# A ring of twelve buffers for the message windows of a graph network, requested thirteen blocks ahead in the third layer

## The chip, the cores and the metric

One NeuronCore of a Trainium2 chip runs the whole program. The metric is the device time of one execution in microseconds. Five engines run their own instruction streams and meet on semaphores: TensorE (PE), VectorE (DVE), ScalarE (ACT), GpSimd (POOL) and SyncE (SP). SP issues most of the transfers, POOL the gathers and some loads; 16 DMA engines carry them.

## What is computed

A layer norm and a ReLU ahead of three graph layers, batch norm and ReLU between them, and a log softmax at the end, added to the input. All is float32. There are 100,000 nodes with 128 channels and 25,000 edges sorted by their target; the hidden width is 256. Cut to what matters:

```python
def mean_agg(x, src, dst, n):
    msg_sum = segment_sum(x[src], dst, num_segments=n)
    cnt = segment_sum(ones((src.shape[0], 1)), dst, num_segments=n)
    return msg_sum / maximum(cnt, 1.0)

def sage_conv(x, src, dst, Wl, bl, Wr):
    return mean_agg(x, src, dst, x.shape[0]) @ Wl.T + bl + x @ Wr.T

h = maximum(layernorm(x), 0.0)
h = relu(batch_norm(sage_conv(h, src, dst, Wl0, bl0, Wr0), gamma0, beta0))   # 128 -> 256
h = relu(batch_norm(sage_conv(h, src, dst, Wl1, bl1, Wr1), gamma1, beta1))   # 256 -> 256
h = sage_conv(h, src, dst, Wl2, bl2, Wr2)                                    # 256 -> 128
return x + log_softmax(h)
```

## The kernel before

Nodes are taken in 391 blocks of 256 (two nodes on each of 128 partitions), edges in 98 pairs of 128-row tiles. A layer has two pipelines that run together. The edge pipeline gathers the source rows of a pair of tiles (POOL, L624), transposes and multiplies them by Wl (PE), scales them by one over the count, and SP stores them as rows of messages to DRAM (`y`, L516), in the edges' order. The node pipeline loads the rows of two blocks at a time (`rows_in`, L458) and, for each block, a window of 128 message rows from `y` that begins at the block's first edge (`win`, L539). DVE builds a 0/1 matrix that says which message row goes to which node (`select`, `sel`, L1127). PE transposes the block's rows (L723), ACT copies them out with batch norm and ReLU (`n_hT`, L852), and PE adds sel x window (L742) and rows x Wr (L769) in PSUM (`ps_z`).

In the third layer a block then goes through the softmax: DVE adds the bias (`logits`, L1163) and takes the maximum (`top`, L1170), ACT takes the exponentials (L882) and the logarithm (L891), DVE subtracts (`soft_shifts`, L1177) and adds x (`final`, L1186, two instructions a block, into `z_sb`). POOL loads the x rows of two blocks into `x_in` (L458 by way of L648), SP stores two blocks of results (`out_dram`, L458).

What sets the order is written out by hand: each engine runs a list of stages, each with an offset. In its step n an engine runs each stage of its list for block n + offset (`Stage.run`, L364). The steps of different engines are not tied to each other but by semaphores. In the third layer SP's list is `load_rows` at 10 (even blocks only, two at a time), `load_window` at WINDOW[2] = 8, and `store_blocks` at 0 (even blocks only). DVE's is `select` at 5, `soft_shifts` at 0, `logits` at 3, `final` at 0, `top` at 3. PE transposes at 5 and multiplies at 4. POOL's `load_x` stands at 5. Edge stages run every fourth step; their offsets are counted from STORE (L334), which contains WINDOW. `messages_stored` (L518) has SP wait until the messages that a window may need have landed in `y`.

The rings of buffers are six blocks deep: a window is requested when the product that read its buffer six blocks earlier is done (`after(sp, n.prod, i, U)`, L537). A store of two blocks waits for the `final` of the second one (L543), and the load of x for a pair of blocks waits for the `final` of the pair before it in those slots (L646). `apart` (L408) chooses between two forms of the program by the data; here it takes the `Else` branch, where edge and node stages share one list with a loop body of twelve steps.

Of the kernel before, what the change touches and what calls it, by code (L numbers as in the profile page):

```python
# [12 lines left out]
P = 128  # L13
# [4 lines left out]
def gnn_kernel(nc, x, src, dst, Wl0, bl0, Wr0, gamma0, beta0, Wl1, bl1, Wr1, gamma1, beta1, Wl2, bl2, Wr2, out):  # L18
# [11 lines left out]
    GROUPS = -(-(BLOCKS + 1) // PAIRS)  # L30
    U = 6
    R = 3
    EVERY = -(-BLOCKS // PAIRS)
    BODY = EVERY * R
    AHEAD = 3
    LAST_ROW = E - (PAIRS - 1) * ROW
    LINE = ROW
    LINES = PAIRS
    assert BODY % U == 0 and EVERY % 2 == 0
    assert CIN == P and COUT == P and HID == 2 * P and N % 2 == 0 and PAIRS <= P  # L40
    assert GROUPS * PAIRS > BLOCKS


    K_IN = [CIN, HID, HID]
# [12 lines left out]
    with ExitStack() as ctx:  # L57
        def sb(name, shape, dt=F32):
            return ctx.enter_context(nc.sbuf_tensor(name, shape, dt))
# [86 lines left out]

        rows_in = sb("rows_in", [P, U, 2 * HID])
        edge_rows = sb("edge_rows", [P, R, 2 * HID])
        x_in = sb("x_in", [P, U, 2 * CIN])
        win = sb("win", [P, U, HID + 1])  # L150

        class Norm:
            def __init__(self, kind, slots):
# [26 lines left out]
        h_sums = sb("h_sums", [P, 2, BLOCKS])  # L180
        h_sum = sb("h_sum", [P, 2])
        acc_sq = sb("acc_sq", [P, 512])
        t_sb = sb("t_sb", [P, U, 2, COUT])
        neg_max = sb("neg_max", [P, U, 2])
        exp_sum = sb("exp_sum", [P, U, 2])
        log_sum = sb("log_sum", [P, U, 2])
# [27 lines left out]
        def uses(count, slot, slots):  # L214
            return (count - slot + slots - 1) // slots

        class Ring:
# [4 lines left out]

                return (turn + 1 + self.layer * uses(self.count, slot, R)) * 32

            def window(self, slot, turn):
                return (turn + 1 + self.layer * uses(self.count, slot, U)) * 16

            def kept(self, slot, turn):

# [20 lines left out]
            def all_moved(self, two):  # L250
# [1 line left out]

        dma_sems = {"e": (sems("e_loaded", R), sems("e_stored", R)),
                    "n": (sems("n_loaded", U // 2), sems("n_stored", U // 2))}
        window_sems = sems("n_window", U)
        edge, node = [], []
        for l in range(3):
            for kind, into in (("e", edge), ("n", node)):
# [70 lines left out]
        META_COLS = 27  # L329
        META_START = 28  # L330
        MORE_READY = 10
        WINDOW = [6, 5, 8]

        STORE = [AHEAD * EVERY + w + 2 for w in WINDOW]  # L334
        SPLIT = [False, True, False]
# [39 lines left out]

        def blocks(offset, fn):
            return Stage(offset, fn, BLOCKS, U)

        def two(offset, fn):
            return Stage(offset, fn, BLOCKS, U, two_blocks=True)  # L380
# [80 lines left out]
        def _(sp):  # L461
# [47 lines left out]
            for l in range(3):  # L509
                e, n = edge[l], node[l]  # L510
                W = K_OUT[l]

                def store_messages(i, u, t, v, w):

                    sp.wait_ge(e.out, i + 1)
                    sp.dma_start(y_rows(l, i), y_sb[:, v, :, 0:W + 1]).then_inc(e.stored[v], 16)  # L516

                def messages_stored(i, u, t, v, w):  # L518

                    sp.wait_ge(e.stored[v], e.kept(v, w + 1))  # L520
                    sp.sem_inc(s_gate_sp, 1)

                def all_stored():

                    for v in range(R):
                        sp.wait_ge(e.stored[v], e.all_kept(v))

                def load_rows(i, u, t, v, w):


                    for s in (n.rows, n.rows_act) if l == 0 else (n.turned,):
                        after(sp, s, min(i + 1, BLOCKS - 1) if isinstance(i, int) else i + 1, U)
                    two_blocks(sp, x if l == 0 else z_dram[l - 1], rows_in, K_IN[l], i, u, n.loaded[u // 2])

                def load_window(i, u, t, v, w):

                    after(sp, n.prod, i, U)  # L537
                    start = sp.value_load(start_line[0:1, bass.ds(i, 1)], min_val=0, max_val=EPAD)  # L538
                    sp.dma_start(win[:, u, 0:W + 1], y_dram[l][bass.ds(start, P), :]).then_inc(n.win[u], 16)  # L539

                def store_blocks(i, u, t, v, w):

                    sp.wait_ge(n.out, min(i + 2, BLOCKS) if isinstance(i, int) else i + 2)  # L543
                    two_blocks(sp, z_dram[l] if l < 2 else out, z_sb, HID if l < 2 else COUT, i, u,
                               n.stored[u // 2], store=True)

                passes(sp, apart, [(0, STORE[l], store_messages), (None, AHEAD * EVERY + WINDOW[l], messages_stored)],
                       lambda with_more: [two((10, 8, 10)[l], load_rows), blocks(WINDOW[l], load_window), two(0, store_blocks)],
                       all_stored)
                for c in range(U // 2):  # L550
                    sp.wait_ge(n.stored[c], n.all_moved(c))
# [105 lines left out]
        def _(pe):  # L657
# [46 lines left out]
            for l in range(3):  # L704
# [4 lines left out]
                def stages(r, kind, with_more=False):  # L709
# [16 lines left out]
                    def product(i, u, t, v, w):  # L726

                        q = filled(i) if kind == "n" else P
                        if kind == "n":
                            pe.wait_ge(r.sel, i + 1)  # L730
                            pe.wait_ge(r.win[u], r.window(u, t))
                        ps = r.products[v % len(r.products)]

                        after(pe, r.out if kind == "e" else (r.sq if l < 2 else r.top), i, len(r.products))
                        if kind == "n" and SPLIT[l]:
                            for j in range(2):
                                for part in (win_hi, win_lo):
                                    pe.matmul(ps[0:q, j * W:(j + 1) * W], sel_r[:, v, j, 0:q], part[:, v, 0:W],  # L738
                                              start=(j == 0 and part is win_hi), stop=False, skip_group_check=True)
                        elif kind == "n":  # L740
                            for j in range(2):
                                pe.matmul(ps[0:q, j * W:(j + 1) * W], sel[:, v, j, 0:q], win[:, u, 0:W],  # L742
                                          start=(j == 0), stop=False, skip_group_check=True)

                        def window(m, k):
                            pe.wait_ge(r.more_sel, k + 1)
                            for j in range(2):
                                mm = pe.matmul(ps[0:q, j * W:(j + 1) * W], sel_more[:, j, 0:q], win_more[:, 0:W],
                                               start=False, stop=False, skip_group_check=True)
                            mm.then_inc(r.more_done, 1)  # L750

                        if with_more:
                            for_each_more(pe, i, window)
                        if SPLIT[l]:
                            pe.wait_ge(r.parts, i + 1)
                            hi, lo = r.hT_parts
                            side, p = int(kind == "n"), v % hi.shape[1]
                            for j in range(2):
                                for c in range(CH[l]):
                                    for h, wt in ((hi, w_hi), (lo, w_hi), (hi, w_lo)):  # L760
                                        mm = pe.matmul(ps[0:q, j * W:(j + 1) * W], h[:, p, c, j, 0:q], wt[:, side, c, 0:W],  # L761
                                                       start=(kind == "e" and j == 0 and c == 0 and h is hi and wt is w_hi),
                                                       stop=(j == 1 and c == CH[l] - 1 and wt is w_lo), skip_group_check=True)
                            mm.then_inc(r.prod, 1)
                            return
                        pe.wait_ge(r.hT, i + 1)
                        for j in range(2):
                            for c in range(CH[l]):
                                mm = pe.matmul(ps[0:q, j * W:(j + 1) * W], r.hT_sb[:, v, c, j, 0:q],  # L769
                                               wT[:, 2 * l + (kind == "n"), c, 0:W],  # L770
                                               start=(kind == "e" and j == 0 and c == 0), stop=(j == 1 and c == CH[l] - 1),
                                               skip_group_check=True)
                        mm.then_inc(r.prod, 1)
# [2 lines left out]

                def node_stages(with_more):
                    turn, product = stages(node[l], "n", with_more)
                    return [blocks((3, 3, 5)[l], turn), blocks((1, 1, 4)[l], product)]

                if SPLIT[l]:
                    pe.wait_ge(s_w_parts, 2)
# [129 lines left out]
        def _(dve):  # L912
# [135 lines left out]
            for l in range(3):  # L1048
                W = K_OUT[l]

                def stages(r, kind, with_more=False):
# [68 lines left out]

                    def select(i, u, t, v, w):

                        dve.wait_ge(r.win[u], r.window(u, t))
                        after(dve, r.prod, i, R)
                        if SPLIT[l]:
                            dve.tensor_copy(win_hi[:, v, :], win[:, u, 0:W]).then_inc(s_hi, 1)
# [68 lines left out]

                    further = [blocks((1, 1, 4)[l], select_more)] * with_more
                    if l == 0:
                        return ([blocks(4, norm), blocks(7, stat), blocks(3, select), blocks(7, aggregate), blocks(5, rstd)]
                                + further + [blocks(0, sums), blocks(5, shift)])
                    if l == 1:  # L1200
                        return [blocks(2, upper), blocks(2, select), blocks(2, lower)] + further + [blocks(0, sums)]
                    return ([blocks(5, select)] + further
                            + [blocks(0, soft_shifts), blocks(3, logits), blocks(0, final), blocks(3, top)])

                passes(dve, apart, stages(edge[l], "e"), lambda with_more: stages(node[l], "n", with_more))
# [51 lines left out]
```

## Time and profile before

| what | value |
|---|---|
| median of 3 runs | 3260.22 us (3259.72 to 3265.65) |
| profiled execution | 3262.56 us |
| its span, first to last instruction | 3260.9 us |
| mean granted TensorE clock | 0.97 of 2.4 GHz |
| first layer's blocks | about 109 to 1080 us |
| second layer's blocks | about 1090 to 2185 us |
| third layer's blocks | about 2218 to 3259 us |

The span is the part of the execution that the profile sees, here 1.7 us short of its time. Times within the trace count from the span's start. Busy shares are over the stretch named beside them; a DMA share is the mean busy share of the 16 DMA engines.

### The profile page before, as it was taken

How to read it: one execution, taken by the hardware profiler on the slowest of the kernel's cores; microseconds unless marked ns; L12 is line 12 of the kernel's file. 1: busy time of each engine (PE TensorE's matmuls, PEld its weight loads, DVE VectorE, ACT ScalarE, POOL GpSimd, SP SyncE). 2: the span in 40 equal slices, each digit the busy share in tenths (PEclk: the TensorE clock that was granted, in tenths of full speed). 3: DMA queues.
4: the chain of work that ended last, by engine and by line, in shares of the span. 5: the costliest groups of instructions: out<-in, count | busy, mean ns of one | idle time of the engine just before them, and what ended most of it. 6: DMA issues, size and time to landing. Idle time of an engine off the chain costs nothing.

```text
span 3260.9 us, 99938 instructions
## 1 busy us (share of the span) xinstructions
PE 2939.0 (90%) x21392; PEld 2745.7 (84%) x21393; DVE 2741.5 (84%) x9676; ACT 2791.3 (86%) x8719; POOL 1139.9 (35%) x1105
## 2 busy tenths in 40 slices
PE   1899999999998899999999999988888888888888
PEld 0677777777776899999999999987887888888888
DVE  3899999999997799999999999985666666666667
ACT  1899999999997799999999999977787787887888
POOL 2322222222210574444444444304333333333331
PEclk8899999999999999999999999999999999999999
DMA  1688888888886788898998898867888888888888
GB/s 40 210 255 259 256 258 258 256 257 256 261 254 214 234 277 280 280 281 277 282 276 282 277 282 277 277 204 236 261 250 257 249 259 252 260 258 252 261 260 244
DMA packets 613210, 824.69 MB, mean 253 GB/s; under 512 B 56870, under 2 KB 384804, under 8 KB 613092
## 3 DMA queue, kind: packets, MB, share of 16 engines
q1 hardware_dynamic: 572164, 707.54, 69.2%
q0 software_dynamic: 40928, 115.88, 12.9%
q8 instruction: 37, 0.61, 0.1%
q14 instruction: 81, 0.66, 0.1%
HBM read 502.24 MB, written 320.96 MB: 252 GB/s over the span
## 4 chain that ended last, share of the span: by engine, by line
PE 36%; DMA 16%; SPq 7%; issue 5%; DVE 4%; ACT 1%; POOL 1%; DVEq 0%; POOLq 0%; ACTq 0%
PE ps_z L761 16%; DMA win<-y 15%; PE ps_t L723 5%; PE ps_z L738 5%; PE ps_m L761 4%; SPq L538 3%; SPq L458 2%; PE ps_z L769 2%; PE ps_m L723 2%; PE ps_z L742 1%; SPq L539 1%; DVE z_sb L1186 1%; SPq L516 1%; DMA y<-y_sb 1%; POOL idx_ring L620 1%
## 5 line engine op out<-in xcount | busy, mean ns | idle before, releaser
L852 ACT ACTIVATE n_hT<-ps_t,shift_c,scale_c 128x256 f32<-128x256 f32 x1564 | 835.4, 566 | 125.0 <-PE ps_t L723 123.2
L769 PE MATMUL ps_z<-wT,n_hT 128*128 128x128 f32 (+1 forms) x4692 | 832.7, 315 | 0.0
L742 PE MATMUL ps_z<-win,sel 128*128 128x256 f32 (+1 forms) x3128 | 666.6, 337 | 145.6 <-DVE sel L1127 145.4
L769 PEld LDWEIGHTS ps_z<-wT,n_hT 128*128 128x128 f32 x4692 | 695.6, 196 | 40.8
L624 POOL DMA_INDIRECT edge_rows<-z,idx_ring x392 | 578.4, 1476 | 239.6 <-POOL idx_ring L620 167.3
L742 PEld LDWEIGHTS ps_z<-win,sel 128*128 128x128 f32 x3128 | 480.9, 195 | 195.0 <-DVE sel L1127 170.0
L1127 DVE TENSOR_SCALAR sel<-node_of_col,block_base,win 128x256 f32<-128x256 f32 x782 | 322.5, 412 | 368.7 <-DMA win<-y 365.0
L620 POOL COPY idx_ring<-src_col 128x2 int32 (+1 forms) x294 | 206.6, 703 | 1156.8 <-DVE e_h_rows L1082 516.5
L1155 DVE TENSOR_TENSOR acc_sq<-acc_sq,z_sq 128x512 f32<-128x512 f32 (+1 forms) x782 | 532.4, 681 | 6.1 <-ACT z_sq L875 5.7
L873 ACT ACTIVATE z_sb<-ps_z 128x512 f32<-128x512 f32 (+1 forms) x782 | 479.2, 613 | 44.4 <-PE ps_z L761 32.8
L875 ACT ACTIVATE z_sq<-ps_z 128x512 f32<-128x512 f32 (+1 forms) x782 | 482.4, 617 | 0.0
L723 PE MATMUL ps_t<-ident,rows_in 128*128 128x128 f32 x3128 | 477.4, 276 | 5.4 <-DMA rows_in<-z 5.4
L761 PE MATMUL ps_z<-w_hi,n_hT_hi 128*128 128x256 f32 x1564 | 444.2, 284 | 0.0
L761 PE MATMUL ps_z<-w_hi,n_hT_lo 128*128 128x256 f32 x1564 | 443.6, 284 | 0.0
L761 PE MATMUL ps_z<-w_lo,n_hT_hi 128*128 128x256 f32 x1564 | 443.0, 283 | 0.0
L882 ACT ACTIVATE z_sq<-t_sb,neg_max 128x128 f32<-128x128 f32 (+1 forms) x782 | 305.2, 395 | 120.1 <-DVE neg_max L1170 119.2
L723 PEld LDWEIGHTS ps_t<-ident,rows_in 128*128 128x128 f32 x3128 | 372.8, 143 | 5.8 <-DMA rows_in<-z 5.8
L458 POOL DMA_DIRECT2D x_in<-in_x x195 | 146.0, 749 | 561.4 <-DVE z_sb L1186 559.1
L761 PEld LDWEIGHTS ps_z<-w_lo,n_hT_hi 128*128 128x128 f32 x1564 | 300.5, 192 | 0.0
L761 PEld LDWEIGHTS ps_z<-w_hi,n_hT_lo 128*128 128x128 f32 x1564 | 300.2, 192 | 0.0
L761 PEld LDWEIGHTS ps_z<-w_hi,n_hT_hi 128*128 128x128 f32 x1564 | 300.0, 192 | 0.2
L1118 DVE TENSOR_TENSOR n_hT_lo<-n_hT,n_hT_hi 128x512 fp32r<-128x512 f32 x391 | 267.8, 685 | 0.0
(174 smaller groups left out, 6227.1 us busy)
## 6 DMA issues: line engine op xcount, KB each, us to landing
z<-z_sb SPq DMA_DIRECT2D x390, 512.0 KB, 4.0
rows_in<-z SPq DMA_DIRECT2D x390, 512.0 KB
win<-y SPq DMA_DIRECT2D x782, 128.5 KB, 3.1
y<-y_sb SPq DMA_DIRECT2D x196, 257.0 KB
rows_in<-in_x SPq DMA_DIRECT2D x195, 256.0 KB
x_in<-in_x POOLq DMA_DIRECT2D x195, 256.0 KB
out_dram<-z_sb SPq DMA_DIRECT2D x195, 256.0 KB, 3.7
win<-y SPq DMA_DIRECT2D x391, 64.5 KB, 5.0
```

The lines of the kernel that those rows point to most:

```text
L624: pool.indirect_dma_start(out=edge_rows[:, u, a * K_IN[l]:(a + 1) * K_IN[l]], out_offset=None, in_=source, in_offset=bass.IndirectOffsetOn ...
L723: mm = pe.transpose(ps[:, (2 * c + j) * P:(2 * c + j) * P + q], a, ident[0:q, 0:q])
L742: pe.matmul(ps[0:q, j * W:(j + 1) * W], sel[:, v, j, 0:q], win[:, u, 0:W], start=(j == 0), stop=False, skip_group_check=True)
L761: mm = pe.matmul(ps[0:q, j * W:(j + 1) * W], h[:, p, c, j, 0:q], wt[:, side, c, 0:W], start=(kind == "e" and j == 0 and c == 0 and h is hi ...
L769: mm = pe.matmul(ps[0:q, j * W:(j + 1) * W], r.hT_sb[:, v, c, j, 0:q], wT[:, 2 * l + (kind == "n"), c, 0:W], start=(kind == "e" and j == 0 ...
L852: ins = act.activation(r.hT_sb[:, v, c, :, 0:q], a, ACT.Relu, bias=shift_c[:, l - 1, c:c + 1], scale=scale_c[:, l - 1, c:c + 1], accum_out ...
L873: act.activation(z_sb[0:q, u, :], ps_z[v][0:q, :], ACT.Copy).then_inc(r.out, 1)
L875: act.activation(z_sq[0:q, v, :], ps_z[v][0:q, :], ACT.Square).then_inc(r.sq, 1)
L882: ins = act.activation(z_sq[0:q, v, j * COUT:(j + 1) * COUT], t_sb[0:q, u, j, :], ACT.Exp, bias=neg_max[0:q, u, j:j + 1], accum_out=exp_su ...
L1118: dve.tensor_tensor(lo[:, p, :, :, 0:q], r.hT_sb[:, v, :, :, 0:q], hi[:, p, :, :, 0:q].bitcast(F32), ALU.subtract).then_inc(r.parts, 1)
L1127: ins = dve.tensor_scalar((sel_r if SPLIT[l] else sel)[:, v, :, :], node_of_col[:, :, :], block_base[:, bass.ds(i, 1)], win[:, u, W:W + 1] ...
L1155: dve.tensor_tensor(acc_sq[0:q, :], acc_sq[0:q, :], z_sq[0:q, v, :], ALU.add).then_inc(r.acc, 1)
```

## The change

The ring `win` has twelve buffers (WINDOWS) in place of six, with a semaphore each. The request for a window waits for the product of twelve blocks earlier in place of six, in all three layers. WINDOW[2] is 13 in place of 8, so that SP requests block n + 13 in its step n of the third layer; as STORE contains WINDOW, the edge stages of that layer move five steps earlier with it. To make room, `x_in` and `t_sb`, used in the third layer alone, become views of `w_raw`, which holds the weights as loaded until PE has transposed them ahead of the first layer. The other branch of `passes` (`with_more`) keeps six buffers and the old offset.

```diff
+    WINDOWS = 12
...
-        x_in = sb("x_in", [P, U, 2 * CIN])
-        win = sb("win", [P, U, HID + 1])
+        x_in = w_raw[:, :, 1, :]
+        win = sb("win", [P, WINDOWS, HID + 1])
...
-        t_sb = sb("t_sb", [P, U, 2, COUT])
+        t_sb = w_raw[:, :, 0, :].rearrange("p u (j f) -> p u j f", j=2)
...
-            def window(self, slot, turn):
-                return (turn + 1 + self.layer * uses(self.count, slot, U)) * 16
+            def window(self, slot, turn, slots):
+                return (turn + 1 + self.layer * uses(self.count, slot, slots)) * 16
...
-        window_sems = sems("n_window", U)
+        window_sems = sems("n_window", WINDOWS)
...
-        WINDOW = [6, 5, 8]
+        WINDOW = [6, 5, 13]
...
+        def window_slots(with_more):
+            return U if with_more else WINDOWS
+
+        def windowed(offset, fn, with_more):
+            return Stage(offset, fn, BLOCKS, window_slots(with_more))
...
-                def load_window(i, u, t, v, w):
-
-                    after(sp, n.prod, i, U)
-                    start = sp.value_load(start_line[0:1, bass.ds(i, 1)], min_val=0, max_val=EPAD)
-                    sp.dma_start(win[:, u, 0:W + 1], y_dram[l][bass.ds(start, P), :]).then_inc(n.win[u], 16)
+                def load_window(slots):
+                    def load(i, u, t, v, w):
+
+                        after(sp, n.prod, i, slots)
+                        start = sp.value_load(start_line[0:1, bass.ds(i, 1)], min_val=0, max_val=EPAD)
+                        sp.dma_start(win[:, u, 0:W + 1], y_dram[l][bass.ds(start, P), :]).then_inc(n.win[u], 16)
+                    return load
...
-                       lambda with_more: [two((10, 8, 10)[l], load_rows), blocks(WINDOW[l], load_window), two(0, store_blocks)],
+                       lambda with_more: [two((10, 8, 10)[l], load_rows), windowed((6, 5, 8)[l] if with_more else WINDOW[l], load_window(window_slots(with_more)), with_more), two(0, store_blocks)],
```

`product` on PE and `select` on DVE are run through `windowed` in the same way, and wait with `r.window(u, t, window_slots(with_more))`.

What moves is seen in the order of SP's instructions. In the changed program the line numbers are 7 to 9 higher (L458 is L465, L516 is L523, L538 is L546, L539 is L547); `n2_prod`, `n2_out` and `n2_turned` count products, results and transposes of blocks, `e2_out` pairs of messages ready, `e_stored` messages landed. First the loop of the third layer, from one store of results to the next load of block rows, before:

```order
L458 DMA out_dram<-z_sb 128x2x256
L429 REGISTER_ALU
L538 ISA [waits n2_prod]
L538 TENSOR_LOAD start_line
L538 ISA x2
L539 ISA
L539 DMA win<-y 128x129
L515 ISA
L516 ISA [waits e2_out]
L516 DMA y<-y_sb 128x2x129
L458 ISA [waits n2_turned]
L458 DMA rows_in<-z 128x2x512
```

The same place of the changed program:

```order
L465 DMA out_dram<-z_sb 128x2x256
L522 ISA
L523 ISA [waits e2_out]
L523 DMA y<-y_sb 128x2x129
L436 REGISTER_ALU
L546 ISA [waits n2_prod]
L546 TENSOR_LOAD start_line
L546 ISA x2
L547 ISA
L547 DMA win<-y 128x129
L436 REGISTER_ALU
L465 ISA [waits n2_turned]
```

The store of messages goes ahead of the window instead of behind it; the window is that of five blocks later. Then the start of the third layer on SP, before: the fourth of the messages' stores, the first two loads of block rows, the first window.

```order
L516 DMA y<-y_sb 128x2x129 [waits e_stored2,e2_out]
L458 DMA rows_in<-z 128x2x512
L458 DMA rows_in<-z 128x2x512 [waits e_stored0]
L538 TENSOR_LOAD start_line
L538 ISA x2
L539 ISA
L539 DMA win<-y 128x129
```

In the changed program the fourth store is followed by the first window, which carries the wait for `e_stored0`; from the second window on it reads:

```order
L546 TENSOR_LOAD start_line
L546 ISA x2
L547 ISA
L547 DMA win<-y 128x129
L523 DMA y<-y_sb 128x2x129 [waits e2_out]
L546 TENSOR_LOAD start_line
L546 ISA x2
L547 ISA
L547 DMA win<-y 128x129
L465 DMA rows_in<-z 128x2x512
```

The first load of block rows has moved behind three windows, the wait for the first messages to land and one more store of messages.

## Rows read from the trace of the kernel before

**Rows 1.** The page: busy time of each engine, its share of the span.

```profile
PE 2939.0 (90%) x21392; PEld 2745.7 (84%) x21393; DVE 2741.5 (84%) x9676; ACT 2791.3 (86%) x8719; POOL 1139.9 (35%) x1105
```

**Rows 2.** Stretches: length, busy PE, PEld, DVE, ACT, POOL, clock, DMA share, GB/s.

```profile
130.00:1080.00 950.00, 888.99 (x4444) 737.36 (x4443) 873.33 (x4127) 895.62 (x2838) 234.29 (x279) 0.99 0.80 250
1200.00:2000.00 800.00, 798.92 (x6800) 798.72 (x6798) 798.83 (x1915) 732.04 (x2055) 375.29 (x216) 1.00 0.89 279
2300.00:3200.00 900.00, 769.34 (x6361) 747.93 (x6361) 605.09 (x2262) 724.90 (x2508) 323.41 (x415) 0.95 0.86 256
```

**Rows 3.** Stretches of the third layer, L1186 alone: length, DVE busy (instructions), the rest.

```profile
2231.00:2300.00 69.00, 16.31 (x54) 0.98 0.85 256
2300.00:3200.00 900.00, 202.78 (x670) 0.95 0.86 256
3200.00:3261.00 61.00, 17.63 (x59) 0.96 0.79 237
```

**Rows 4.** Waits from 2300 to 3200 us: in total, times, longest.

```profile
POOL x_in L458 <- DVE z_sb L1186: 468.0, 85, 6.3
DVE sel L1127 <- DMA win<-y: 293.6, 248, 3.3
```

**Rows 5.** Chain of waits from 2700 to 2760 us: start, length, what.

```profile
2730.45 0.36 DVE z_sb L1186
2730.98 0.40 SPq L458
...
2732.83 0.40 SPq L516
...
2734.75 5.15 DMA win<-y
...
2741.03 0.36 DVE z_sb L1186
```

**Rows 6.** The tile `win` from 2300 to 3150 us.

```profile
DMA to landing us min/median/max: 3.7/5.0/5.9
```

**Rows 7.** Waits of SP's queue from 2300 to 3200 us.

```profile
SPq L521 <- DMA y<-y_sb: 2.4, 3, 1.1
SPq L538 <- PE ps_z L769: 0.5, 1, 0.5
```

**Rows 8.** Waits in the first layer, 90 to 1080 us.

```profile
DVE sel L1127 <- DMA win<-y: 27.7, 80, 1.7
```

**Rows 9.** One of the stretches of 5 us, columns as in rows 2.

```profile
2465.00:2470.00 5.00, 3.05 (x27) 2.81 (x27) 2.70 (x11) 3.90 (x15) 0.55 (x1) 1.00 1.02 324
```

**Rows 10.** Timeline of SP, 2203 to 2223 us: start, length, what.

```profile
2203.65 9.12 SPq L516 DMA_DIRECT2D y<-y_sb  x4
2212.82 3.34 SPq L458 DMA_DIRECT2D rows_in<-z  x2
2216.95 1.50 SPq L539 DMA_DIRECT2D win<-y  x2
2218.49 0.50 SPq L516 DMA_DIRECT2D y<-y_sb  x1
```

**Rows 11.** DMA queues from 1200 to 2000 us: packets, MB, share of 16 engines.

```profile
q0 software_dynamic: 6912, 18.88, 10.2%
```

**Rows 12.** DMA queues and issues (KB each, us to landing) from 2400 to 3100 us.

```profile
q0 software_dynamic: 16640, 51.13, 23.7%
...
win<-y SPq DMA_DIRECT2D x260, 64.5 KB, 5.0
```

**Rows 13.** Waits from 3200 to 3261 us.

```profile
DVE sel L1127 <- DMA win<-y: 13.2, 11, 3.4
```

**Rows 14.** The tensor `out_dram` from 2300 to 3150 us.

```profile
DMA to landing us min/median/max: 2.4/4.7/6.2
```

**Rows 15.** Groups by line on POOL, 2300 to 3150 us: busy, mean ns.

```profile
L624 POOL DMA_INDIRECT edge_rows<-z,idx_ring x158 | 166.3, 1053 | 100.3 <-POOL idx_ring L620 65.9 <-issue 32.8 <-DVE z_sb L1186 1.5
L458 POOL DMA_DIRECT2D x_in<-in_x x157 | 117.9, 751 | 438.6 <-DVE z_sb L1186 437.8 <-issue 0.5
```

More of the change, by code:

```diff
@@ L38, in gnn_kernel @@
     LINES = PAIRS
-    assert BODY % U == 0 and EVERY % 2 == 0
+    assert BODY % U == 0 and BODY % WINDOWS == 0 and EVERY % 2 == 0
     assert CIN == P and COUT == P and HID == 2 * P and N % 2 == 0 and PAIRS <= P
-    assert GROUPS * PAIRS > BLOCKS
+    assert GROUPS * PAIRS > BLOCKS and U == 6
     K_IN = [CIN, HID, HID]
@@ L730, in product @@
                             pe.wait_ge(r.sel, i + 1)
-                            pe.wait_ge(r.win[u], r.window(u, t))
+                            pe.wait_ge(r.win[u], r.window(u, t, window_slots(with_more)))
                         ps = r.products[v % len(r.products)]
@@ L778, in node_stages @@
                     turn, product = stages(node[l], "n", with_more)
-                    return [blocks((3, 3, 5)[l], turn), blocks((1, 1, 4)[l], product)]
+                    return [blocks((3, 3, 5)[l], turn), windowed((1, 1, 4)[l], product, with_more)]
                 if SPLIT[l]:
@@ L1121, in select @@
                     def select(i, u, t, v, w):
-                        dve.wait_ge(r.win[u], r.window(u, t))
+                        dve.wait_ge(r.win[u], r.window(u, t, window_slots(with_more)))
                         after(dve, r.prod, i, R)
@@ L1197, in stages @@
                     if l == 0:
-                        return ([blocks(4, norm), blocks(7, stat), blocks(3, select), blocks(7, aggregate), blocks(5, rstd)]
+                        return ([blocks(4, norm), blocks(7, stat), windowed(3, select, with_more), blocks(7, aggregate), blocks(5, rstd)]
                                 + further + [blocks(0, sums), blocks(5, shift)])
                     if l == 1:
-                        return [blocks(2, upper), blocks(2, select), blocks(2, lower)] + further + [blocks(0, sums)]
-                    return ([blocks(5, select)] + further
+                        return [blocks(2, upper), windowed(2, select, with_more), blocks(2, lower)] + further + [blocks(0, sums)]
+                    return ([windowed(5, select, with_more)] + further
                             + [blocks(0, soft_shifts), blocks(3, logits), blocks(0, final), blocks(3, top)])
```

## The prediction

> **What bounds the kernel now.** The first thing to look for is an engine that is full. The page's own shares show none over the whole span [rows 1], so the layers have to be taken apart. The table by stretches [rows 2] has one stretch in each layer's middle. In the first layer ScalarE (ACT) is busy 895.62 of 950 us, 0.94. In the second TensorE (PE) is busy 798.92 of 800 us, full. In the third nothing is full: PE 0.85, ACT 0.81, DVE 0.67, the DMA engines 0.86. The third layer therefore waits for something, and the other two have little to gain from an earlier load.
>
> How long a block of the third layer takes is read by counting its last stage, `final` at L1186, two instructions a block [rows 3]: 670 of them in 900 us are 335 blocks of 2.687 us. By the same count one block costs 769.34/335 = 2.30 us of PE (part of it at 1.2 in place of 2.4 GHz: the mean granted clock is 0.95 there), 724.90/335 = 2.16 us of ACT, 605.09/335 = 1.81 us of DVE, and 0.86 x 2.687 = 2.31 us of all the DMA engines.
>
> The waits say for what: DVE's selection (L1127) waits 293.6 us for `win`, 248 times [rows 4]. That is 0.88 us a block, but not all of it is to be had, as DVE would else be idle elsewhere. The chain of waits shows the loop that sets the pace [rows 5]: `final` ends (2730.45), SP issues the output's store (2730.98), the messages' store (2732.83), the block rows, and then a window (2734.75); the window is waited for over 5.15 us; the selection it frees stands in DVE's program one step ahead of the next `final` of the chain (2741.03). From one to the other 10.58 us pass. That is four blocks: the window requested in the even step n+2 is that of block n+10, DVE selects block n+10 in its step n+5, and the chain began with `final` n+1. 10.58/4 = 2.65 us, against 2.687 counted. The loop explains the pace to 2%.
>
> **The change, part by part.** *The window's distance.* At 13 in place of 8 the same SP position requests block n+15, which DVE selects five steps later. The loop then has nine blocks for the same 10.58 us, 1.18 us a block, and it no longer binds; even at the longest landing seen, 5.9 us in place of 5.15 [rows 6], it is 1.26. *The twelve buffers.* The wait ahead of a window's request is then for the product of block n+1 in step n, long done when the store of the pair before it has been issued (that store waits for `final` of block n-1, and the product runs four blocks ahead); SP's waits for a product are 0.5 us in 900 now [rows 7]. In the first two layers the distances stay 6 and 5. The first layer's selections wait 27.7 us for windows [rows 8]; all of that would be the upper end, but SP issues the window after the same load of block rows as before, and ACT bounds that layer: I count nothing there.
>
> *What a block then costs.* DMA 2.31, PE at most 2.30, ACT 2.16 us lie close together, so the next bound is how full one of them can run beside the others. The lower end is a DMA share of 1.0, which stands in the trace for 5 us at a time [rows 9]: 2.31 us. The upper end is the 0.89 of the second layer [rows 2], where DMA was not what was waited for: 2.31/0.89 = 2.60 us. I take 0.94, which is what ACT holds as the bound of the first layer beside engines nearly as full, and about midway: 2.31/0.94 = **2.45 us**.
>
> *The start of the layer.* The edge stages start five steps earlier relative to the blocks, and on SP three windows and a messages' store now stand ahead of the first load of block rows, where four messages' stores stood alone. In the trace that load starts at 2212.82, the first windows, which wait for the fourth pair's messages, at 2216.95 [rows 10]. If the rows go behind three windows and a store (1.50 us for two windows, 0.50 for a store), they go at about 2218, 5 us later. Below: if the windows' wait ends sooner without 1 MB of rows ahead of it, nothing; above: 10 us, if the further edge stages ahead of PE's first block come on top in full. I take +5 us.
>
> *The reuse of the weights' buffer.* `x_in` and `t_sb` now lie in `w_raw`, whose last reader is done before the first layer. No instruction is added. But two neighbouring slots of `x_in` no longer touch in a partition (1 KB each with 1 KB between them, for one piece of 2 KB). The other side, x in DRAM, is in 1 KB pieces already. I take nothing, and bound it from above by the price of gathered rows. In the second layer the software queue carries only gathers: 0.102 x 16 x 800 us for 18.88 MB is 69 ns per 1000 bytes [rows 11]. In the third it is 0.237 x 16 x 700 = 2654 us for 51.13 MB [rows 12]; 130 gathers of 131 kB at 69 ns are 1179 us, which leaves 1475 us for 34.1 MB of x, 43 ns. At 69 ns x would cost 26 ns x 131 kB / 16 engines = 0.21 us a block more.
>
> *The end of the layer.* From 3200 us on 29.5 blocks take under 61 us [rows 3] and selections still wait 13.2 us for windows [rows 13]; ACT and DVE fill a part of that: I take -5 us.
>
> **Sum.** 335 x (2.687 - 2.45) = 79.4 us; the 27 blocks of the first stretch [rows 3], 69/27 = 2.56 us each, 27 x 0.11 = 2.9; the end 5; the start -5: 82.3 us less. The profiled execution took 3262.56 us, so 3180; the median of the runs is 2.3 us below the profiled one, so **3178 us**.
>
> **Rivals.**
> - *DMA runs full, ACT and PE keep up* (2.32 us a block). For it: windows with a share of 1.0; a longer distance lets SP queue transfers sooner. Against it: three engines within 7% of each other get in each other's way. 335 x 0.367 + 6 + 5 - 5 = 129 less: 3131 us.
> - *Another wait takes the window's place, at about 2.59 us.* Two candidates. SP must see a pair's messages landed two steps after it issued their store; the loop is that landing plus SP's other issues, about 3.3 us, over four blocks: (6.2 + 3.3)/4 = 2.38 with the longest landing of windows and stores seen [rows 6, 14], 2.59 if the landing grows to 7.1. And x for block n+5 is asked for after `final` n: 0.6 us of `final` [rows 3], two gathers of 1.05 ahead of it on POOL and 0.75 to issue it [rows 15], a landing: 9.65/5 = 1.93 with 6.2, 2.59 with 9.5. Against it: POOL's request now waits for `final` and not for a gather [rows 4], and SP waited 2.4 us for messages in 900 [rows 7]. 335 x 0.097 = 32 less: 3228 us. The Trainium skill (DMA: Bandwidth & Descriptors, Issuing engines are not separate DMA queues) says that transfers of all issuing engines run on the same 16 DMA engines and interleave; an earlier request moves no fewer bytes. The trace bears that out in that a 64.5 KB window takes 5.0 us in the median, behind larger transfers in the queues [rows 12].
> - *The DMA engines are full at 0.86.* Then a window asked for earlier only waits longer in the queue, and start and end cancel: 3260 us. Against it: 0.89 over 800 us, and 1.0 for 5 us.
> - *Slower: x gets dearer.* If the load of x is cut smaller on the SBUF side at the full 0.21 us, DMA is 2.52 us a block, at the second layer's 0.89 2.83 us: 335 x 0.145 = 49 more, 3309 us. At that share it turns to a loss from 0.08 us a block on. Against it: the pieces in DRAM are what they were. The Trainium skill (Perfetto Trace Analysis, Contiguity and DMAs) holds that contiguity matters within an SBUF partition's line, which is just what is given up here; no run here shows its price yet.
>
> **How the numbers follow.** Forecast (2.38 to 2.52 us a block, 3153 to 3203 us): 0.53. DMA full: 0.15. Another wait: 0.19. No gain: 0.06. Slower by x: 0.07. The range from 3135 to 3232 holds the forecast, most of the second and third case: about 0.8. Faster by over 0.2% (6.5 us, about what a measurement of this kernel can tell): the first three, 0.87; within 0.2%: 0.06; slower: 0.07.
>
> **What will show it.** Right: the wait of the selection for `win` in the third layer falls from 294 us per 900 to under 30; the chain there no longer runs through `win`; `final` comes every 2.4 to 2.5 us; the DMA share is above 0.92. In the layer's start the first load of block rows comes about 5 us later after the first messages' store. The first two layers keep their length to 3 us. Wrong: the DMA share is still 0.86 and DVE or PE waits for `rows_in` or x; SP waits for messages' stores; the software queue's share rises per byte; or the first layer's time moves.

## The result, and the profile after

The changed kernel takes 3168.69 us in the median of 4 runs (3164.46 to 3175.07), against 3260.0 us before: a ratio of 0.9729, 95% interval 0.9714 to 0.9743. The forecast was 3178 us. The profiled execution took 3175.07 us, its span is 3173.4 us.

The three layers by stretches of the changed kernel (columns as in [rows 2]; length, busy PE, PEld, DVE, ACT, POOL, granted clock, DMA share, GB/s):

```profile
130.00:1080.00 950.00, 885.12 (x4441) 733.11 (x4439) 872.35 (x4124) 897.29 (x2839) 235.46 (x282) 0.99 0.81 251
1200.00:2000.00 800.00, 800.00 (x6815) 800.00 (x6814) 800.00 (x1918) 734.32 (x2059) 364.02 (x214) 1.00 0.90 279
2300.00:3100.00 800.00, 719.18 (x6218) 699.70 (x6217) 599.30 (x2209) 703.41 (x2457) 309.66 (x407) 0.99 0.94 281
```

The first two layers did not move. In the third the DMA share went from 0.86 to 0.94 and ACT from 0.81 to 0.88. How many blocks that is, is counted again with `final` alone, which is L1195 now:

```profile
2300.00:3100.00 800.00, 199.05 (x656) 0.99 0.94 281
```

656 instructions are 328 blocks, 2.439 us each, against 2.687 in [rows 3]. Over the 335 blocks that [rows 3] counted in 900 us, this is 83 of the 87.5 us by which the span is shorter.

The waits of the same stretch (in total, times, longest), first of the engines, then of SP's queue; they answer to [rows 4, 7]. `w_raw` stands for `x_in` on POOL and for `t_sb` on DVE, as both are views of it now:

```profile
POOL w_raw L465 <- DVE z_sb L1195: 374.5, 118, 5.4
DVE w_raw L1172 <- PE ps_z L778: 184.8, 219, 4.8
...
PE ps_t L732 <- DMA rows_in<-z: 71.9, 80, 2.8
```

```profile
SPq L528 <- DMA y<-y_sb: 71.6, 69, 2.5
SPq L546 <- PE ps_z L778: 1.1, 2, 0.8
SPq L465 <- DVE z_sb L1195: 0.2, 1, 0.2
```

The selection's wait for `win`, 293.6 us before, is gone from the list. Two others have come. PE waits for block rows. And SP waits 71.6 us until a pair's messages have landed (L528, 2.4 us before); a pair comes every four blocks, which is called a turn from here on, and it waits in 69 of about 82 turns. SP's wait for `final` ahead of a store of results has gone, so DVE is now ahead of SP. Before, from 2300 to 3200 us, it read:

```profile
SPq L458 <- DVE z_sb L1186: 193.3, 85, 3.0
```

Who sets the pace is read from the chain of waits, 2700 to 2760 us (start, length, what):

```profile
2718.30 0.39 SPq L523
...
2726.84 5.86 DMA y<-y_sb
...
2737.17 5.14 DMA y<-y_sb
...
2743.71 0.35 SPq L547
2744.27 0.38 SPq L465
...
2745.48 0.34 SPq L547
2746.02 0.40 SPq L465
2746.68 6.67 DMA y<-y_sb
...
2757.27 4.99 DMA y<-y_sb
```

`win` no longer stands in it. The chain is now: messages' store, landing, then a window, the block rows, a window and the results' store, all issued by SP, then the next messages' store. From 2737.17 to 2757.27 are two turns, 20.10 us; over six turns from 2698.43 us on it is 9.81 us a turn, 2.45 us a block. In one of the six, from 2718.30 to 2726.84, no landing stands in the chain: there SP's own issues fill the turn, 8.54 us or 2.13 us a block, so SP itself is not far from full. The time from a messages' store to its landing, over the whole stretch, is

```profile
DMA to landing us min/median/max: 4.4/5.5/6.8
```

and from the landing to the next messages' store SP's other issues take 4.3 us (2742.35 to 2746.68 in one of the turns shown).

At the start of the layer SP's timeline (answering to [rows 10]) shows the first load of block rows at 2218.48, behind three windows and a fifth messages' store:

```profile
2203.08 7.71 SPq L523 DMA_DIRECT2D y<-y_sb  x4
2214.40 1.48 SPq L547 DMA_DIRECT2D win<-y  x2
2215.92 1.44 SPq L523 DMA_DIRECT2D y<-y_sb  x1
2218.10 0.33 SPq L547 DMA_DIRECT2D win<-y  x1
2218.48 0.43 SPq L465 DMA_DIRECT2D rows_in<-z  x1
```

The first `final` comes at 2234.52, against 2231.59 before, 2.9 us later. The start and the end of the layer, `final` alone (answering to [rows 3]):

```profile
2231.00:2300.00 69.00, 17.01 (x56) 0.98 0.92 282
3112.40:3173.40 61.00, 18.19 (x60) 0.94 0.83 255
```

### The profile page after: what moved, and what is told of

The parts are those of the page before. It is cut to its first block, busy times and chain, and to the rows that moved or that the text cites. A ratio compares the mean times of both kernels' runs of the same rounds, so it can differ in the third digit from the quotient of the medians.

```text
span 3173.4 us, 100430 instructions
## 1 busy us (share of the span) xinstructions
PE 2903.6 (91%) x21392; PEld 2712.9 (85%) x21393; DVE 2751.3 (87%) x9676; ACT 2786.5 (88%) x8719; POOL 1103.0 (35%) x1105
## 4 chain that ended last, share of the span: by engine, by line
PE 54%; DMA 19%; SPq 10%; issue 8%; ACT 4%; DVE 4%; POOL 1%; ACTq 0%; DVEq 0%; POOLq 0%
PE ps_z L770 17%; DMA y<-y_sb 12%; PE ps_t L732 8%; PE ps_z L778 8%; PE ps_z L751 7%; PE ps_z L747 6%; PE ps_m L770 4%; SPq L546 4%; SPq L465 3%; DMA win<-y 3%; DMA rows_in<-z 3%; SPq L547 2%; PE ps_m L732 2%; PE ps_m L778 2%; ACT y_sb L873 1%
## 5 line engine op out<-in xcount | busy, mean ns | idle before, releaser
L778 PE MATMUL ps_z<-wT,n_hT 128*128 128x128 f32 (+1 forms) x4692 | 821.8, 312 | 0.2 <-ACT n_hT L861 0.2
L778 PEld LDWEIGHTS ps_z<-wT,n_hT 128*128 128x128 f32 x4692 | 683.4, 193 | 42.4 <-ACT n_hT L861 0.6
L751 PE MATMUL ps_z<-win,sel 128*128 128x256 f32 (+1 forms) x3128 | 648.1, 330 | 0.0
L629 POOL COPY idx_ring<-src_col 128x2 int32 (+1 forms) x294 | 176.0, 599 | 1186.9 <-DVE e_h_rows L1091 515.7
L751 PEld LDWEIGHTS ps_z<-win,sel 128*128 128x128 f32 x3128 | 473.7, 192 | 24.6
L732 PEld LDWEIGHTS ps_t<-ident,rows_in 128*128 128x128 f32 x3128 | 362.3, 141 | 105.2 <-DMA rows_in<-z 84.9
L1172 DVE TENSOR_TENSOR w_raw<-ps_z,bias 128x256 f32<-128x256 f32 x391 | 165.9, 424 | 226.1 <-PE ps_z L778 212.5
L465 POOL DMA_DIRECT2D w_raw<-in_x x195 | 144.6, 742 | 478.2 <-DVE z_sb L1195 462.8
L891 ACT ACTIVATE z_sq<-w_raw,neg_max 128x128 f32<-128x128 f32 (+1 forms) x782 | 304.8, 396 | 0.0
```

What stands on the lines that cost most here:

```text
L465: eng.dma_start(*((there, here) if store else (here, there))).then_inc(s, 16)
L732: mm = pe.transpose(ps[:, (2 * c + j) * P:(2 * c + j) * P + q], a, ident[0:q, 0:q])
L891: ins = act.activation(z_sq[0:q, v, j * COUT:(j + 1) * COUT], t_sb[0:q, u, j, :], ACT.Exp, bias=neg_max[0:q, u, j:j + 1], accum_out=exp_su ...
```

## The experiments

Two explanations were open. A: the 16 DMA engines at a share of 0.94 set the pace, as forecast, and SP's wait for messages is only where SP stands meanwhile. B: the loop through the messages' store sets it, the forecast's second rival. All ratios are to the kernel before, run beside them on the same chip; where 700 us are named, they are those from 2300 to 3000 us.

### e1: the messages' store four steps earlier

```diff
         STORE = [AHEAD * EVERY + w + 2 for w in WINDOW]
+        STORE[2] += 4
```

> The changed kernel, with the third layer's edge stages four steps earlier still, so that SP waits for a pair's messages six steps after it issued their store and not two. Theory A (the 16 DMA engines, at a share of 0.94, set the pace; SP's wait for messages is only where SP stands meanwhile): a block stays at 2.42 to 2.46 us, the 71.6 us of SP's waits for messages turn up elsewhere (PE for rows_in, SP for final), 3165 to 3177 us with some 3 us more at the start. Theory B (the loop messages' store, landing, SP's issues, next store, 9.7 us for four blocks, sets the pace): SP's waits for messages fall under 10 us and a block falls to 2.31 to 2.37 us with a DMA share of 0.97 or more, 3135 to 3150 us.

Measured: 3096.76 us, ratio 0.9548 (0.9521 to 0.9576), faster than either theory's figure. In 700 us (first row, `final` alone; second, the longest of SP's waits in total):

```profile
2300.00:3000.00 700.00, 187.32 (x618) 1.00 0.98 304
```

```profile
SPq L466 <- DVE z_sb L1196: 12.4, 35, 0.6
```

309 blocks of 2.265 us; no wait for messages is left. A falls: the same work ran at a DMA share of 0.98, and what had looked like the engines' limit was not one. B's 2.31 to 2.37 us was missed too, to the faster side. PE now waited 35.3 us for gathered edge rows, 7.6 us in the same 700 us of the changed kernel.

### e2: neighbouring slots of x together again

```diff
-        x_in = w_raw[:, :, 1, :]
+        x_in = w_raw[:, 0:3, :, :].rearrange("p a b f -> p (a b) f")
...
-        t_sb = w_raw[:, :, 0, :].rearrange("p u (j f) -> p u j f", j=2)
+        t_sb = w_raw[:, 3:6, :, :].rearrange("p a b (j f) -> p (a b) j f", j=2)
```

> The changed kernel, with x_in in the first half of w_raw and t_sb in the second, so that neighbouring slots of x_in touch in a partition again. If the split of x has a price (the rival that made it slower), the software queue's share falls below 26.0% per 800 us at the same bytes, and with theory A a block gets cheaper by up to 0.2 us: 3110 to 3160 us. If it has none: 26% as it was and 3164 to 3174 us. Theory B expects no change in either case.

Measured: 3159.87 us, ratio 0.9744 (0.9716 to 0.9772), the same as the change's 0.9729 within the intervals, and 574 `final` instructions in 700 us, again 2.44 us a block. (The kernel before took 3244.44 us on this chip, so ratios are compared, not times.) The software queue, in the changed kernel and then in this one, 2300 to 3100 us (packets, MB, share of 16 engines):

```profile
q0 software_dynamic: 20969, 64.42, 26.0%
```

```profile
q0 software_dynamic: 20905, 64.27, 26.3%
```

The split of x costs nothing that shows here. At this point the pace was not set by x, so its share is the better witness, and that did not fall.

### e3: the ring without the distance

```diff
-        WINDOW = [6, 5, 13]
+        WINDOW = [6, 5, 8]
```

> Twelve buffers and the reuse of w_raw, but the window eight blocks ahead as before. If the distance alone is what pays, as predicted: 3256 to 3264 us, selection waits about 290 us per 900 for windows. If the ring's looser wait pays too: some of the 91 us, and windows requested while the product they used to wait for is still running.

Measured: 3247.63 us, ratio 1.0012 (0.9997 to 1.0028): as before. 261 blocks in 700 us, 2.682 us each, and the selection waits as it did:

```profile
DVE sel L1136 <- DMA win<-y: 224.2, 192, 3.1
```

Twelve buffers and the reuse of `w_raw` alone do nothing; the distance pays.

### e4: ten blocks ahead

```diff
-        WINDOW = [6, 5, 13]
+        WINDOW = [6, 5, 10]
```

> Twelve buffers and the window ten blocks ahead. By the window's loop, six blocks for 10.6 us or 1.8 us a block, which no longer binds: the same 2.44 us a block under both theories, and the start of the layer loses 2 to 3 us less: 3163 to 3172 us. If landing under the fuller queues is far longer than it was (over 9 us), selections wait again and it is 3190 us or more.

Measured: 3082.11 us, ratio 0.9505 (0.9475 to 0.9535). Neither theory had that. 633 `final` instructions in 700 us are 316.5 blocks of 2.212 us, at a DMA share of 0.99:

```profile
2300.00:3000.00 700.00, 191.34 (x633) 1.00 0.99 311
```

```profile
SPq L528 <- DMA y<-y_sb: 31.8, 45, 2.1
```

So a *shorter* distance is faster by 2% than the change. Besides the length of the distance one thing differs: ten is even, thirteen odd. STORE contains WINDOW, so with an odd distance the messages' store falls into SP's odd steps, right behind the results' store, and with it the wait; with an even one both stand ahead of the block rows, with a window between the results' store and the messages' one. Theory P from here on: that place is the cost. Its rival D: each block of distance makes the queues longer. The next two tell them apart. The selection waits for windows again with ten, 76.3 us in the 700; e5 has no such wait and is no faster, so it does not set the pace.

### e5: twelve blocks ahead

```diff
-        WINDOW = [6, 5, 13]
+        WINDOW = [6, 5, 12]
```

> Twelve buffers, window twelve blocks ahead: an even distance, so the messages' store and the wait for messages to land fall into SP's even steps (ahead of the load of block rows), and POOL's gather into its odd steps, as with ten and eight. Theory P (the place of these stages beside the others, odd or even, is what cost the change its last 0.2 us a block; the distance beyond ten costs nothing): 2.19 to 2.24 us a block as with ten, ratio to the kernel before 0.950 to 0.955. Theory D (each further block of distance queues more transfers and makes the messages land later): between ten and thirteen, 2.30 to 2.40 us a block, ratio 0.960 to 0.970.

Measured: 3087.33 us, ratio 0.9515 (0.9494 to 0.9536), 314 blocks in 700 us, 2.229 us each. P holds, D falls: from ten to twelve nearly nothing is lost, from twelve to thirteen 2%.

### e6: thirteen ahead, edge stages one step earlier

```diff
+        STORE[2] += 1
```

> The changed kernel, thirteen ahead, with the edge stages of the third layer one step earlier: the messages' store falls into SP's even step ahead of the block rows, three steps ahead of the wait that stays in the odd step, and POOL's gather into its odd step ahead of x. Theory P: SP's waits for messages fall from 72 us per 800 to under 25, 2.20 to 2.28 us a block, ratio 0.950 to 0.958. Theory D, or that an odd distance as such is the fault (order of the windows in SP's queue): 2.38 to 2.45 us, ratio 0.968 to 0.975.

Measured: 3064.38 us, ratio 0.9436 (0.9417 to 0.9454), 322 blocks in 700 us, 2.174 us each, faster than theory P's 2.20 to 2.28. SP shows no wait for messages there any more. An odd distance as such is no fault; one step in the edge stages is worth 3% of the whole kernel.

### e7: ten ahead, edge stages two steps earlier

```diff
-        WINDOW = [6, 5, 13]
+        WINDOW = [6, 5, 10]
...
+        STORE[2] += 2
```

> Ten ahead, edge stages two steps earlier, so that SP waits for messages four steps after their store and not two; all places odd or even as with ten. If the rest of SP's wait for messages (31.8 us per 700 with ten) still sets the pace: it vanishes and a block takes 2.15 to 2.19 us, ratio 0.943 to 0.948. If the DMA engines at a share of 0.99 do: 2.20 to 2.23 us as it was, waits move to PE for rows_in and DVE for windows, ratio 0.950 to 0.953 with 2 us more at the start.

Measured: 3062.06 us, ratio 0.9434 (0.9415 to 0.9454), 323 blocks in 700 us, 2.167 us each. The stretch by engines:

```profile
2300.00:3000.00 700.00, 699.56 (x6125) 687.27 (x6124) 608.57 (x2178) 682.94 (x2419) 312.10 (x399) 1.00 1.00 318
```

PE is full, the DMA share is 1.00, ACT 0.98, and the chain of waits over the 700 us stays on ACT. SP is nearly full as well: its waits come to 14.3 us in the 700, and to 0.3 us in e6. Which of the four sets this pace was not tried. The wait for messages is gone, and 0.045 us a block against e4 with it.

### e8: ten ahead with six buffers

```diff
-        WINDOW = [6, 5, 8]
+        WINDOW = [6, 5, 10]
```

This is an edit of the kernel before, without any of the rest of the change.

> The kernel before (six buffers, its own x_in and t_sb) with the window ten blocks ahead. SP's request in step n then waits for the product of block n+4. If the ring is needed for the distance: SP stands waiting for products, the stores and block rows behind it come late, 2.35 us a block or more, ratio 0.97 or above. If PE is far enough ahead of SP anyway: 2.21 us a block, ratio 0.950 to 0.953, and the ring of twelve is worth nothing at ten.

Measured: 3083.81 us, ratio 0.9493 (0.9472 to 0.9513), 313 blocks in 700 us, 2.236 us each, 0.03 over the figure expected; SP shows no wait for products there. One number in the kernel before gives what twelve buffers give at ten, and more than the change. The landing of the messages differs with the place of their store. From the store to its landing it is

```profile
DMA to landing us min/median/max: 3.4/4.6/5.8
```

in e8, with the store ahead of the block rows, against 5.5 us in the median with the store right behind the 256 KB of the results' store. That the results' store is what delays it is likely and was not tried by itself.

### e9 and e10: only the messages' store, only the gather

e6 moved all edge stages. These two each move one of them, in the changed kernel:

```diff
-                passes(sp, apart, [(0, STORE[l], store_messages), (None, AHEAD * EVERY + WINDOW[l], messages_stored)],
+                passes(sp, apart, [(0, STORE[l] + (l == 2), store_messages), (None, AHEAD * EVERY + WINDOW[l], messages_stored)],
```

> The changed kernel, thirteen ahead, with nothing moved but SP's store of messages in the third layer, one step earlier: from behind the store of results to ahead of the load of block rows, three steps ahead of the wait for it. If the place of store and wait is the cause: SP's waits for messages fall under 25 us per 800 and a block takes 2.20 to 2.30 us, ratio 0.945 to 0.960 (the upper part if the gather in POOL's even step is next in line, as it was with the store four steps earlier). If the cause is the gather's place: 2.40 to 2.45 us, ratio 0.968 to 0.975.

```diff
-                passes(pool, apart, [(0, STORE[l] + (21 if l == 0 else 11), gather)], pool_stages)
+                passes(pool, apart, [(0, STORE[l] + (21, 11, 12)[l], gather)], pool_stages)
```

> The changed kernel with nothing moved but POOL's gather in the third layer, one step earlier, into the odd step ahead of the load of x. If the place of the messages' store is the cause: nothing changes, 2.43 to 2.45 us a block, ratio 0.970 to 0.976. If the gather's place is: 2.20 to 2.30 us, ratio 0.945 to 0.960.

Measured: e9 3092.86 us, ratio 0.9502 (0.948 to 0.9524), 312.5 blocks in 700 us, 2.240 us each; e10 3166.96 us, ratio 0.973 (0.9708 to 0.9753), 285 blocks, 2.456 us each, the same as the change. First e9's waits of SP, then e10's:

```profile
SPq L465 <- DVE z_sb L1195: 17.0, 37, 0.6
SPq L465 <- PE ps_t L732: 7.8, 17, 0.8
```

```profile
SPq L528 <- DMA y<-y_sb: 75.7, 70, 2.1
```

The place of SP's messages' store alone makes 2.44 into 2.24, and SP's wait for messages is gone. The gather's place does nothing while that wait holds the pace. In e9 PE's wait for gathered rows comes next, as in e1:

```profile
PE ps_m L732 <- DMA edge_rows<-z,idx_ring: 30.9, 39, 1.9
```

e6, which moves the store, the gather and the edge stages of the other engines, gets the rest, 2.174; which of those besides the store it needs was not separated.

### e11: six buffers, ten ahead, edge stages two steps earlier

```diff
-        WINDOW = [6, 5, 8]
+        WINDOW = [6, 5, 10]
...
+        STORE[2] += 2
```

Two edits of the kernel before.

> The kernel before, six buffers, with the window ten ahead and the third layer's edge stages two steps earlier. If the ring of twelve is worth nothing at all: as with twelve buffers, 2.16 to 2.18 us a block, PE full, ratio 0.941 to 0.946. If SP's wait for the product of block n+4 shows once PE is full: selections wait for windows, 2.20 us or more, ratio 0.948 or above.

Measured: 3070.23 us, ratio 0.9427 (0.9401 to 0.9453), 321.5 blocks in 700 us, 2.177 us each; PE is busy 698.14 of 700 us. SP waits 18.1 us for products (L539), but the selections wait only 0.9 us for windows. The ring is not needed here either.

### e12: eight ahead, edge stages two steps earlier

```diff
         STORE = [AHEAD * EVERY + w + 2 for w in WINDOW]
+        STORE[2] += 2
```

Also an edit of the kernel before.

> The kernel before, window eight ahead, with nothing changed but the third layer's edge stages, two steps earlier. As the window's loop bounds it there: 2.68 to 2.70 us a block, ratio 0.998 to 1.003. If the messages' store also held the kernel before: 2.6 us or less, ratio under 0.99.

Measured: 3278.04 us, ratio 1.0067 (1.0045 to 1.0088), 256 blocks in 700 us, 2.734 us each: the window's loop held, as expected, but the time missed the expectation to the slower side. The chain still runs through `win`, with 10.7 to 11.5 us from one window to the next in it (2603.49, 2614.18, 2625.21, 2636.69). In this version the messages' store stands in the same SP step as the wait for the pair before; whether that is what lengthens the loop was not tried.

## Why the prediction was right, and what in it was luck

*The loop that bound the kernel before* was the window's, as read from the chain: e3 keeps all of the change but the distance, and the time is that of the kernel before (ratio 1.0012); e8 changes nothing but the distance, and the selections' wait falls from 224.2 us in e3's 700 to 107.9.

*The next bound, 2.45 us a block:* measured 2.439, at a DMA share of 0.94, the very figure. That was luck, for the step "DMA 2.31 us a block, at a share of 0.94" failed as a mechanism. What set the pace was the case named as second rival, SP's wait for messages, weighed there at 2.38 us and 2.59. One term of that was mis-sized: from the landing to the next store SP's other issues take 4.3 us and not 3.3, for which the prediction names no row. The landing was 5.5 in the median, and (5.5 + 4.3)/4 = 2.45 us. The forecast bound and the rival fell on the same number, and the range would not have told them apart; e1, e6 and e9 did. Of the signs written down, those of being right came (the first load of block rows 6.2 us later after the first messages' store, for about 5), and one of being wrong with them: SP waits for messages' stores. The bound "DMA share 1.0: 2.31 us" was wrong too: the share went to 1.00 at 2.167 us a block (e7).

*The ring, the distances of the first two layers:* nothing, as predicted (e3, the stretches after).

*The split of x:* nothing, as predicted (e2). The share of the software queue per MB is 26.0% x 16 x 800 us / 64.42 MB, 52 ns per 1000 bytes, as it was before, 2654 us / 51.13 MB.

*The start of the layer:* the block rows came where they were put, 2218.48 for "about 2218", but the first `final` only 2.9 us later for 5, within its bounds of 0 and 10.

*The first blocks and the end:* sized too low and too high, and the two nearly cancel. From the first `final` to 2300 us 28 blocks took 65.5 us, 2.34 us each and not 2.45, against 2.53 before counted in the same way: 5 us less for the 2.9 taken. The last 61 us hold 60 `final` instructions, for 59 before: about 1 us less, not 5.

*The order of SP's rows.* The document ahead of the result shows that the messages' store moves ahead of the window, to right behind the results' store, and the prediction read only the start of the layer from it. Undoing that one move is worth 2.439 - 2.240 = 0.2 us a block (e9), 67 us over 335 blocks. In e9 the store also stands three steps ahead of its wait in place of two; e4 and e5 keep the two steps and come to the same 2.21 and 2.23 us.

## What to carry to other kernels

When a load that sets the pace is asked for earlier, write down the other loops that pass through the same issuing queue, with the issue time of everything between a wait and the next request, before taking a resource's share as the next bound. An offset that is shared by other stages moves them too: here a distance of ten in place of eight, one number, gave 5%, a distance of thirteen with twice the buffers 2.7%, because odd and even put a store at another place in the queue. A share of 0.9 on DMA engines is no proof of a limit; ask what they wait for.

## What the runs showed of the hardware

The busy share of the DMA engines is not a fixed cost per byte. A block moves about the same bytes in all versions (256 GB/s x 2.687 us and 318 GB/s x 2.167 us are 688 and 689 kB), but share times block time goes from 2.31 us before to 2.29 after the change, 2.19 in e4 and 2.17 in e7. At a share of 1.00 the rate was 318 GB/s for this mixture, where 256/0.86 would have given 298. An estimate of a floor made from a share at part load was 7% too high (2.31 for 2.17 us). The trace before had a sign of it: [rows 9] shows 324 GB/s at a share of 1.02, and 688 kB at that rate are 2.12 us. As a share above 1 stands there, 1.00 is not shown to be a ceiling either. Why the busy time per byte falls at higher shares was not tried.
